# Order of PE work in a causal attention loop: both maximum steps ahead of the second score pair, products with V last

**Profile.** One profiled execution on the slowest core, in us unless ns is written; L12 is line 12 of the kernel. 1 busy time (PEld: TensorE's weight loads), 2 busy tenths in 40 slices (PEclk: granted clock), 3 DMA queues, 4 the chain that ended last, 5 costly groups with the idle time before them and its releaser, 6 DMA issues. The chain is left out here.

```text
span 1965.6 us, 32506 instructions
## 1 busy us (share of the span) xinstructions
PE 1805.2 (92%) x11313; PEld 1100.0 (56%) x11313; DVE 1165.3 (59%) x1549; ACT 963.0 (49%) x1867; POOL 1001.1 (51%) x1345
## 2 busy tenths in 40 slices
PE   6959999999999999999998764999999999999996
PEld 5713333333333334333332653888888888888885
DVE  5567778787877878778785666333333333333336
ACT  6605666666656666666667530333333333333335
POOL 4715334354254433534544516666666666666644
PEclk9958999999999999999999875999999999999997
DMA  5694265283644727365331543236335663536433
GB/s 176 166 159 133 70 108 161 96 175 100 107 140 101 185 70 144 117 111 161 103 123 44 200 158 152 69 68 202 70 98 171 201 201 70 182 89 203 95 100 91
DMA packets 115205, 254.15 MB, mean 129 GB/s; under 512 B 16142, under 2 KB 63956, under 8 KB 110932
## 3 DMA queue, kind: packets, MB, share of 16 engines
q1 hardware_dynamic: 88924, 205.50, 37.3%
q0 software_dynamic: 26128, 46.59, 10.2%
HBM read 167.06 MB, written 84.97 MB: 128 GB/s over the span
## 5 line engine op out<-in xcount | busy, mean ns | idle before, releaser
L811 ACT ACTIVATE at_probs<-at_ps_s 128x512 f32<-128x512 f32 (+3 forms) x1280 | 595.1, 536 | 387.1 <-PE at_ps_s L757 199.7
L835 DVE TENSOR_REDUCE at_mx<-at_ps_m 128x2 f32<-128x1024 f32 (+3 forms) x640 | 658.3, 1062 | 158.0 <-PE at_ps_m L713 81.2
L1390 PE MATMUL mx_ps_xz<-w_buf,mx_h_hi 128*128 x1420 | 454.4, 401 | 2.6 <-DVE mx_h_lo L1528 2.6
L713 PE MATMUL at_ps_m<-at_k,at_q 96*128 96x512 bf16 (+3 forms) x1280 | 367.6, 360 | 34.7 <-PEq L294 15.3
L757 PE MATMUL at_ps_s<-at_q,at_k 108*128 108x512 bf16 (+3 forms) x1280 | 368.9, 355 | 22.5 <-DVE at_q L853 11.6
L1347 POOL DMA_INDIRECT mx_got<-xn_d,rows_g x284 | 273.4, 963 | 182.8 <-PE mx_ps_ho L1383 106.7
L775 PE MATMUL at_ps_o<-at_probs,at_v 128*32 128x512 f32 (+3 forms) x2560 | 303.4, 546 | 3.7 <-ACT at_o_t L819 1.1
L757 PEld LDWEIGHTS at_ps_s<-at_q,at_k 108*128 108x128 bf16 x1280 | 107.5, 98 | 347.7 <-ACT at_probs L811 245.4
L1390 PEld LDWEIGHTS mx_ps_xz<-w_buf,mx_h_hi 128*128 128x128 f32 x1420 | 258.4, 189 | 55.7 <-issue 3.2
L1390 PE MATMUL mx_ps_xz<-w_buf,mx_h_lo 128*128 x710 | 282.3, 398 | 0.0
L1547 DVE TENSOR_TENSOR mx_a_lo<-mx_ps_ho,mx_a_hi 128x512 fp32r<-128x512 f32 x71 | 49.2, 693 | 314.6 <-ACT mx_a_hi L1507 314.6
(11 more groups left out here) (206 smaller groups left out, 2401.1 us busy)
## 6 DMA issues: line engine op xcount, KB each, us to landing
wexp<-ex_out SPq DMA_DIRECT2D x96, 512.0 KB, 2.9
w_buf<-wexp SPq DMA_DIRECT2D x32, 1536.0 KB, 12.7
ex_raw<-win_t SPq DMA_DIRECT2D x80, 256.0 KB, 4.7
ex_taps<-taps_t SPq DMA_DIRECT2D x64, 256.0 KB, 4.3
qk_parts<-pj_part SPq DMA_DIRECT2D x32, 384.0 KB, 2.8
at_q<-qk_parts SPq DMA_DIRECT2D x48, 256.0 KB, 9.2
at_k<-qk_parts SPq DMA_DIRECT2D x48, 256.0 KB, 20.2
mx_got<-xn_d,rows_g POOLq DMA_INDIRECT x284, 2.7
```

Source lines behind the costliest of these rows:

```text
L713: ins = pe.matmul(ps_m[:, slot, i, 0:width], qb[b][0:QK_ROWS, h, rows:rows + P], kb[b][0:QK_ROWS, h, ch * 512:ch * 512 + width], start=Tru ...
L811: act.activation(probs[:, unit % 2, h, 0:width], ps_s[:, s % S_BANKS, 0:width], ACT.Exp, scale=SCORE_SCALE).then_inc(exped, 1)
L835: dve.tensor_reduce(mx[:, q % 2, qt, 2 * pair:2 * pair + 2, ch], ps_m[:, slot, :, 0:width], AX.X, ALU.max).then_inc(slot_read, 1)
L1390: ins = pe.matmul(out, a[:, h[0], h[1]], z, start=first and k == 0, stop=last and k == 2)
```

**Starting point.**

- median of 3 runs: 1967.35 us (1964.05 to 1967.44)
- profiled execution, its own time: 1967.82 us
- span of its profile: 1965.6 us
- PE busy: 1805.2 us (92%)
- DVE busy: 1165.3 us (59%)
- ACT busy: 963.0 us (49%)
- POOL busy: 1001.1 us (51%)

**Task.**

```python
q = einsum('bse,hed->bhsd', x, Wq); k = ...; v = ...      # x is layer-normed, (2, 2048, 256)
scores = einsum('bhsd,bhtd->bhst', q, k) / sqrt(16)
scores = where(causal, scores, -inf)
out = einsum('bhst,bhtd->bhsd', softmax(scores), v)       # added to the residual
```

**Modification.** The list of a unit becomes: two scores, `turn`, all slot steps of the unit, `add`, two scores, `value`, `copy`. A unit without slot steps keeps its order (three scores, `value`, one score). All engines follow the same list; no operation, shape or buffer changes.

```diff
-        cut = 1
+        turn = x > 1 and tiles[x - 2][:2] != tiles[x - 1][:2]
         before = 2 if mine else 3
-        order += [("score", b, q, u, h) for h in range(before)] + mine[:cut]
-        if x:
-            order.append(("value",) + tiles[x - 1])
-        order += [("score", b, q, u, h) for h in range(before, GRP)]
+        order += [("score", b, q, u, h) for h in range(before)]
+        if turn:
+            order.append(("turn",) + tiles[x - 2][:2])
+        order += mine
+        if turn:
+            order.append(("add",) + tiles[x - 2][:2])
+        late = [("score", b, q, u, h) for h in range(before, GRP)]
+        value = [("value",) + tiles[x - 1]] if x else []
+        order += late + value if mine else value + late
         if x and tiles[x - 1][:2] != tiles[x][:2]:
             order.append(("copy",) + tiles[x - 1][:2])
-        turn = x > 1 and tiles[x - 2][:2] != tiles[x - 1][:2]
-        if turn:
-            order.append(("turn",) + tiles[x - 2][:2])
-        order += mine[cut:]
-        if turn:
-            order.append(("add",) + tiles[x - 2][:2])
```

**Estimate beforehand.** PE was taken to bound attention, with its work unchanged and only waits moving. Third steps +15, place copies +15, turn +14 and waits on exponentials -13 sum to +31 us: 1998 us, range 1968 to 2030 us.

**Outcome.** New time over old: 1.0177, so slower.

The changed kernel took 2000.09 us (median of 4 runs, 1997.72 to 2000.62), the kernel before 1965.7 us in the same session: ratio 1.0177, 95% interval 1.0162 to 1.0193, slower by about 34 us. The span of the profiled execution grew from 1965.6 to 1995.3 us, by 29.7 us; the change's own profiled execution took 1997.72 us.

The account below looks back on a forecast made before the run.

Parts of the forecast that it names:

- The turn: Attention's turn, two scores behind its copy, holds a slot the second step wants: 0.5 us for 28 turns, +14 us.
- Third steps: In 32 units a third step waits 0.94 us for its maximum slot: 30 us in place of 14.7, +15 us.
- The place copies: 32 place copies of 0.91 us push the next unit's DVE reads past their slack; about half reaches PE, +15 us.
- The gain of 13 us: Score products stop waiting on exponentials: 7.7 us, and about as much again in the weight loads, -13 us.
- The other outcome that the prediction named: DVE's backlog is soaked up, third steps wait no longer, only waits on exponentials go: 1952 us; chance of faster 0.13.
- The pair itself: Two maximum steps back to back: second read about 3.0 us after the first starts, slot wanted at 3.4: no wait.

**Why the prediction was right in time, and where its terms were off.**

The prediction was 1998 us, 31 us above before, with PE waiting more and computing the same; measured were 2000.09 us, 34 us above. The main cause of the loss is the place of the turn, the transposition of a finished block's output: with it alone moved behind the products with V the kernel took 1970.69 us (ratio to before 1.0021, against 1.0177 for the change), 26 us less by the profiled spans and 31 us less by the ratios. The total was right, but it was put together from terms that missed in both directions, and one part of it, PE's clock, was not in the sum at all.

- **The turn, forecast at 14 us, is 26 to 31 us.** The prediction had the mechanism, "the turn follows its copy with only two scores between, and holds a slot that the unit's second step wants", and sized it at half. The rows give 17.6 us for waits on the copy at 32 turns in place of 4, 7.1 us for the second `max` step behind a turn, and 4.2 us for the fourth slot step of 8 units. The mis-sized part is the copy: it takes 0.60 us, it starts only when ACT has finished the exponentials of the second score pair, and PE is at the turn before that, so each turn waits about 0.65 us before any slot is held. With the order of before and the turn alone moved ahead, the kernel took 1982.09 us, 15 us more than before, with 15.4 us of waits on the copy (3.2 us before) and 5.3 us of the turn's waits for its slot: the products with V need not move for the turn to cost.
- **Third steps, forecast at 15 us more.** A unit's third step in the two slots waits until DVE has read the first. The wait per step was right (0.94 us forecast; 0.89 us behind a full pair in the trace, 1.00 us behind a `max` and a lift), though it shows at 24 steps where 32 were forecast, eight of them fourth steps behind a turn. The wait of `max` steps on DVE rose by 16.5 us over the whole span. Its worth as time is smaller: with every third step deferred as well, the kernel with the turn moved went from 1970.69 to 1965.87 us, 4.8 us less. A deferred step is read late, and with the third steps alone deferred the second steps of units waited 20.3 us in place of 6.3 us.
- **The place copies, forecast at 15 us, are the step that failed.** They were to push the next unit's reads past their slack. Scores that wait for `place` waited 7.3 us after the change, less than the 11.6 us before, and all plain second `max` steps together waited 6.3 us. The slack that the prediction gave a pair, 0.4 us, was enough but for 21 waits of 0.3 us.
- **The lift, not forecast.** Its wait on GpSimd, which cuts the maximum into three parts, rose from 3.3 to 12.1 us, since fewer PE steps now lie between the last maximum and the lift. With the turn and the third steps already moved, moving the lift back too took the wait away and gained nothing that can be told (ratio 0.9993, against 0.9986 without this move, the intervals overlapping): the place copy behind it came later, the scores waited 4.5 us more for that, and the clock fell to 1.2 GHz at six of these longer waits, which cost about 7 us (an estimate: half of the 14.0 us more that PE was busy at the lower clock).
- **The gain of 13 us came back, but mostly by another way.** Scores were to wait less on exponentials, by 7.7 us in the wait view and about as much again in the weight loads. The wait view shows 3.8 us of it (7.7 to 3.9 us), and no run shows the part in the weight loads as time. What else came back is the clock, which the prediction left out: with the same 11313 matmuls PE's busy time fell by 8.4 us. In the kernel before, PE ran at 1.2 GHz in five stretches between 200 and 1090 us of the span, 23.9 us in all; four of them go with waits of 1.66 us for `place`. After the change these waits are 1.04 us, and PE held 2.4 GHz over that stretch, worth about 9.9 us over attention (an estimate: half of the 19.8 us less that PE was busy at the lower clock). That the two together come to about 13 us is luck. (The other outcome that the prediction named, 1952 us, takes off some 15 us for this gain, where its sum takes off 13.) The Trainium skill, "Perfetto Trace Analysis", section "Identifying the Most-Contended Engine", says that TensorE's busy share is a poor measure of how near it is to its best because matmuls are pipelined. The trace agrees in so far as matmuls overlap, 896 full score products of the kernel before having a mean of 389 ns each but only 280.8 us of busy time together.
- **The pair itself was forecast to run without a wait, and costs no time that can be told.** With the turn and the third steps moved behind the products with V, and the `max` steps still back to back, the kernel took 1965.87 us, ratio 0.9986 with an interval of 0.9967 to 1.0006. Waits remain all the same: PE's idle time is 8.4 us above that of the kernel before, and fewer stretches at the lower clock give back about 7.1 us of it (an estimate). What the pair would cost at an equal clock is not shown.

So the total came out right by luck, as the missed terms roughly balanced: the turn was 12 to 17 us too small, the lift's 9 us of waiting was left out, the place copies were 15 us too large, and third steps some 10 us too large as time.

**What to carry to other kernels.**

When a step is moved ahead in an order that all engines follow, follow its operands back through the queue of the engine that makes them: how much stands in that queue ahead of the producer counts, and not only when the producer's own input was ready. In a ring of two buffers, two steps back to back cost no time that could be told here, with a reader that keeps up over a unit, but a third step waited 0.89 to 1.00 us here, most of a read of 1.22 us. A wait that has been removed is worth its time only if the next consumer down the line doesn't take it up; here 9.6 us of waiting went with the lift and the time stayed. And when PE's busy time changes though its work did not, look at the granted clock before looking for hidden waits.

**What the runs showed of the hardware.**

The place copy on DVE, 12 x 2048 of bf16 from SBUF to SBUF, takes between 0.69 and 1.73 us in the changed kernel; its mean rose from 913 to 1160 ns though nothing about it changed. A slow and a fast one, from the changed kernel and from the kernel before:

```profile
612.14 1.26 POOL L258 TENSOR_TENSOR ex_out<-ex_piece,ex_out 128x512 fp32r<-128x512 f32 x1
612.26 1.69 DVE L852 COPY at_q<-at_lift_row 12x2048 bf16<-12x2048 bf16 x1
```

```profile
621.09 1.27 POOL L258 TENSOR_TENSOR ex_out<-ex_piece,ex_out 128x512 fp32r<-128x512 f32 x1
...
622.40 0.69 DVE L853 COPY at_q<-at_lift_row 12x2048 bf16<-12x2048 bf16 x1
```

The slow copy starts 0.12 us into an operation of GpSimd and ends at 613.95, 0.55 us after that operation's end at 613.40; the fast one starts after GpSimd's operation is over, at 622.36. All 64 copies of the two traces agree. The 34 that took more than 0.70 us started inside an operation of GpSimd and ended 0.55 or 0.56 us after its end. The other 30 took 0.69 or 0.70 us, and none of them started with more than 0.1 us of a GpSimd operation still to run. So the slow copies mostly waited inside their own busy time. The Trainium skill, "SBUF — State Buffer", section "Who interferes with whom", says that copies on DVE can take the port pair shared with GpSimd, which one of the two holds for a whole instruction while the other stands still. These rows agree with that, though no run here took GpSimd's operation away. By the same rows an order that moves DVE's copies can change their length: over 32 copies the sum rose by 7.9 us, from 29.2 to 37.1 us, off PE's path for the most part.

TensorE's granted clock fell to 1.2 GHz 17 times in the seven traces together, between 180 and 1085 us of the span, where attention runs in all of them. Each fall came between 0.8 us before and 1.8 us after the end of one idle wait of PE: 12 times one of 1.66 to 1.84 us for `place`, five times one of 1.87 to 2.87 us for a lift. The stretches lasted 3.4, 6.8 or 10.2 us. With place waits of 1.66 us 6 of 14 went with a fall, with 1.84 us 6 of 7, and with 1.04 to 1.20 us none of 28. Why some waits of one length did and others did not is not shown. How the span goes with the clock shows in 25 runs of the kernel before: at a mean granted clock of 0.959 the span was 1957.8 to 1958.3 us, at 0.951 or 0.952 it was 1966.9 to 1970.0 us.
